# A retention layer and a mixture of experts: gate projection per token from rounded parts, gate multiplied in before the transposition, pads one expert at a time, q k v weights first

**Profile.** How to read it: one execution, slowest core, us unless ns; L and a number is a source line. 1 busy time by engine, 2 the same in 40 slices (tenths; PEclk the granted TensorE clock), 3 DMA queues, 4 the chain that set the end, 5 groups by cost and what they waited for, 6 DMA issues and landing times.

```text
span 1401.2 us, 47611 instructions
## 1 busy us (share of the span) xinstructions
PE 1224.1 (87%) x17760; PEld 1022.1 (73%) x17760; DVE 946.2 (68%) x2819; ACT 613.4 (44%) x1820; POOL 586.7 (42%) x552
## 2 busy tenths in 40 slices
PE   0799999999999999999999999999977876999990
PEld 0677877787787778778777877777766755998780
DVE  3567678768867876877687778878835522447766
ACT  0333343343334334333433343343336654887770
POOL 0222332344344434434443543444436672555550
PEclk9999999999999999999999999999989997999995
DMA  7850010122223212111211211114246464559968
GB/s 182 181 158 10 16 23 17 33 77 70 63 66 89 69 33 66 47 40 41 64 49 40 60 50 44 40 43 120 67 134 180 144 204 130 160 185 307 305 201 296
DMA packets 157699, 143.79 MB, mean 103 GB/s; under 512 B 47955, under 2 KB 146334, under 8 KB 157470
## 3 DMA queue, kind: packets, MB, share of 16 engines
q1 hardware_dynamic: 143649, 102.92, 26.3%
q0 software_dynamic: 13824, 37.83, 7.3%
HBM read 77.59 MB, written 63.04 MB: 100 GB/s over the span
## 4 chain that ended last, share of the span: by engine, by line
PE 58%; DVE 16%; issue 8%; ACT 8%; SPq 3%; POOL 3%; DMA 2%; DVEq 1%; ACTq 0%; POOLq 0%
PE so_bank L697 9%; PE bank L589 8%; PE bank L554 7%; PE bank L582 6%; PE bank L495 6%; PE so_bank L643 4%; PE bank L706 4%; ACT q_split L767 3%; DVE qk_rot L966 3%; PE so_bank L622 3%; DVE qk_rot L970 3%; PE bank L534 3%; DVE qk_cos L968 2%; ACT qk L756 2%; PE so_bank L682 2%
## 5 line engine op out<-in xcount | busy, mean ns | idle before, releaser
L1308 POOL TENSOR_TENSOR rstd<-var_eps,half_neg 128x1 f32<-128x1 f32 x128 | 77.9, 608 | 526.6 <-DVE var_eps L885 526.6
L1330 POOL TENSOR_TENSOR gn_pow<-gn,half_neg 128x16 f32<-128x16 f32 x64 | 189.2, 2956 | 72.4 <-DVE gn L1029 72.4
L1374 POOL DMA_INDIRECT y_rows<-tile_y,tile_dest x160 | 157.7, 985 | 144.5 <-ACT tile_y L847 74.0
L697 PE MATMUL so_bank<-tile_xT,tile_w 128*128 128x128 f32 x1280 | 174.9, 280 | 21.5 <-ACT tile_w L832 10.2
L697 PEld LDWEIGHTS so_bank<-tile_xT,tile_w 128*128 128x128 f32 x1280 | 156.6, 193 | 32.6 <-issue 17.6
L774 ACT ACTIVATE squares<-so_bank 128x528 f32<-128x528 f32 x64 | 39.1, 611 | 276.0 <-PE so_bank L643 276.0
L1339 POOL DMA_INDIRECT slot_rows<-stage,slot_i x128 | 132.9, 1038 | 34.0 <-issue 34.0
L589 PE MATMUL bank<-xnT,wg 128*128 128x128 f32 x1024 | 144.6, 285 | 1.6 <-issue 1.6
L495 PE MATMUL bank<-wqk,xnT_r 128*128 128x512 f32 x384 | 109.8, 417 | 26.5 <-DVE base L931 24.5
L554 PE MATMUL bank<-wo,gated 128*64 128x256 f32 x1024 | 126.4, 388 | 6.2 <-DVE gated L998 3.3
L582 PE MATMUL bank<-xn2T,ws 128*128 128x128 f32 x1024 | 131.3, 282 | 0.5 <-ACT xn2T L780 0.5
(11 more groups left out here) (171 smaller groups left out, 2511.3 us busy)
## 6 DMA issues: line engine op xcount, KB each, us to landing
tile_x<-slot_rows SPq DMA_DIRECT2D x160, 128.5 KB, 2.5
stage<-xn_rows SPq DMA_DIRECT2D x64, 256.0 KB
picked<-y_rows SPq DMA_DIRECT2D x32, 512.0 KB, 5.5
stream<-in_L_attn_x_dram SPq DMA_DIRECT2D x8, 1024.0 KB, 5.4
xn_rows<-xn SPq DMA_DIRECT2D x64, 128.0 KB, 1.7
out_dram<-stream SPq DMA_DIRECT2D x16, 512.0 KB
w<-in_L_ffn_We_dram SPq DMA_DIRECT2D x40, 128.0 KB, 3.0
tab<-table_rotary_dram SPq DMA_DIRECT2D x8, 512.0 KB, 4.0
```

The costliest lines, as they stand in the source:

```text
L697: mm = pe.matmul(h_psum[:, m * P:(m + 1) * P], tile_w[t % 2][:, m, k, :], tile_xT[t % 2][:, k, :], start=(k == 0), stop=(k == 1))
L1308: pool.tensor_tensor(rstd[:, w:w + 1], var_eps[:, w:w + 1], half_neg[:, 0:1], ALU.pow).then_inc(ready, 1)
L1330: pool.tensor_tensor(gn_pow[:, :], gn[:, 2, :], half_neg[:, :], ALU.pow)\
L1374: pool.indirect_dma_start(out=y_rows, out_offset=bass.IndirectOffsetOnAxis(ap=tile_dest[:, t % 8:t % 8 + 1], axis=0), in_=tile_y[t % 4][:, ...
```

**Timings so far.**

| What | Value |
|---|---|
| Time, median of 3 runs | 1404.07 us (1400.66 to 1406.93) |
| The profiled execution's own time | 1403.01 us |
| Its span | 1401.2 us |
| PE busy | 1224.1 us, 87% |
| DVE busy | 946.2 us, 68% |
| ACT busy | 613.4 us, 44% |
| POOL busy | 586.7 us, 42% |

**Reference program.**

```python
g = x @ Wg + bg                                    # x is the normed input, Wg is 256 x 512
qk = einsum(qr, kr) * mask;  qk = qk / clip(abs(qk.sum(-1)), 1)
out = einsum(qk, vr)
out = (out - mu) / sqrt(var + 1e-05)               # per head of 32 values
out = silu(g) * out.reshape(B, S, H * head_dim)
x = x + out @ Wo + bo
x = x + experts(layernorm(x)) + shared(layernorm(x))
```

**Change tried.** The gate goes through the same split product as q, k and v: two terms (four products) before the transposition of `xn2`, the third (two products) behind it. Its result is laid out by token, so VectorE multiplies `normed` by `gate_silu` before the transposition, and ScalarE copies the transposed product to `gated`. The weights of q, k and v and of the gate get semaphores of their own; q, k and v are prepared first, the gate's weights after the first block's remainder. The blank areas are written during blocks 10 and 12; the pads of an expert are issued two per block (first part) and one every second tile (second part), where all sixteen were issued together. The second expert matrices are loaded in two transfers near the end of the blocks.

```diff
 # TensorE, slot
-                    gate(range(3))
+                    if not some(i):
+                        pe.wait_ge(q["wg_ready"], 1)
+                    split_product(bank[1][:, :], xnT_r, wg, q["xnT_left"], i + 1, terms=((0, 0), (0, 1)))
...
-                    gate(range(3, 4)).then_inc(q["gT_ready"], 1)
+                    split_product(bank[1][:, :], xnT_r, wg, q["xnT_left"], i + 1, terms=((1, 0),))\
+                        .then_inc(q["gT_ready"], 1)
...
-            pe.wait_ge(q["w_in"], 16 * W_DMAS)
             pe.wait_ge(q["setup_dve"], 1)
             slot(0, 0, tail=False)
+            pe.wait_ge(q["w_in"], 96)
 # ScalarE, slot, between q_split and the last copy of qkT
+                if tail:
+                    act.wait_ge(q["nT_ready"], t + 1)
+                    if some(t):
+                        act.wait_ge(q["wo_ready"], t)
+                    act.activation(gated[:, :, :], bank[2][:, :].rearrange("p (m n) -> p m n", m=4), ACT.Copy)\
+                        .then_inc(q["nT_taken"], 1)
...
-                    for m in range(2):
-                        act.activation(gate_silu[:, u % 2, m, :], bank[1][:, m * P:(m + 1) * P], ACT.Silu)
-                    for m in range(2, 4):
-                        for x in range(2):
-                            a = act.activation(gate_silu[:, u % 2, m, half(at(m, x))],
-                                               bank[1][:, m * P + x * Q:m * P + (x + 1) * Q], ACT.Silu)
+                    act.activation(gate_silu[:, 0:D], bank[1][:, 0:D], ACT.Silu)
+                    for x in range(2):
+                        a = act.activation(gate_silu[half(1 - x), D:512], bank[1][half(x), D:512], ACT.Silu)
 # VectorE, slot
-                                      .broadcast_to([P, 4, 4, VD]), ALU.mult).then_inc(q["normed_ready"], 1)
+                                      .broadcast_to([P, 4, 4, VD]), ALU.mult).then_inc(q["norm_step"], 1)
+                    dve.wait_ge(q["norm_step"], t + 1)
+                    dve.wait_ge(q["gT_taken"], t + 1)
+                    dve.tensor_tensor(normed[:, :], normed[:, :], gate_silu[:, :], ALU.mult).then_inc(q["normed_ready"], 1)
...
-                    dve.tensor_tensor(gated[:, :, :], bank[2][:, :].rearrange("p (m n) -> p m n", m=4),
-                                      gate_silu[:, 1 - u % 2, :, :], ALU.mult).then_inc(q["nT_taken"], 1)
 # VectorE, preparation
-            dve.wait_ge(q["w_in"], 16 * W_DMAS)
-            for whole, last in ((wqk_f, lastqk), (wv_f, lastv), (wg[:, :, :], lastg)):
+            dve.wait_ge(q["wqkv_in"], 240)
...
             left_of_xnT(0)
+            dve.wait_ge(q["wg_in"], 80)
+            shifted(wg_f, lastg).then_inc(q["g_shifted"], 1)
+            dve.wait_ge(q["g_rounded"], 1)
+            dve.tensor_tensor(wg[:, 1, :, :], wg_f, wg[:, 0, :, :].bitcast(F32), ALU.subtract).then_inc(q["wg_ready"], 1)
 # SyncE
-                if t == B * (CH0 + 2) + 1:
-                    pads(0)
+                if B * (CH0 + 1) <= t < B * (CH0 + 2):
+                    for e in range(2):
+                        pad(0, 2 * (t - B * (CH0 + 1)) + e)
...
-                if t == 50:
-                    pads(1)
+                if 50 <= t < 50 + 2 * E and t % 2 == 0:
+                    pad(1, (t - 50) // 2)
```

More of the change, by code:

```diff
@@ L167, in build @@
             wv = sa("wv", [P, 2, 2, 512], F32R)
-            below2 = sa("below2", [P, E // 2, D])
+            wg = sa("wg", [P, 2, 2, 512], F32R)
             wqk = sa("wqk", [P, 2, 2, 512], F32R)
-            wg = sa("wg", [P, 2, 512])
             wo = sa("wo", [P, 4, D])
             ws13 = sa("ws13", [P, 2, 512])
+            normed = sa("normed", [P, H * VD])
+            gated = sa("gated", [P, 4, P])
             tab = sa("tab", [P, 2, 2, 512])
@@ L190, in build @@
             val = sa("val", [P, H, VW])
-            gate_silu = sa("gate_silu", [P, 2, 4, P])
+            gate_silu = sa("gate_silu", [P, 512])
             probs = sa("probs", [P, 4, 4, Q])
             squares = sa("squares", [P, 4, 4 * VW])
-            normed = sa("normed", [P, H * VD])
-            gated = sa("gated", [P, 4, P])
             kv_new = sa("kv_new", [P, 2, 2, PW])
@@ L227, in build @@
         group_lt = cst[:, C_LT:C_LT + G * G].rearrange("p (g k) -> p g k", g=G)
-        names = """const_in rot_in x_in w_in b_in expert_in brow_in part_out bias_in be_in
+        names = """const_in rot_in x_in wqkv_in wg_in w_in b_in expert_in brow_in part_out bias_in be_in
             setup_step parts_ready setup_dve setup_pool
-            xnT_ready xnT_taken xnT_left w_shifted w_rounded
+            xnT_ready xnT_taken xnT_left w_shifted w_rounded v_centred v_rounded g_shifted g_rounded wg_ready
             qk_ready qk_taken v_ready v_taken gT_ready gT_taken qkT_ready
@@ L235, in build @@
             rot_step rot_ready ln1_step ve1_ready rstd1_ready xn_ready gn_step gn_ve_ready gn_pow_ready
-            normed_ready ln2_step ve2_ready qsplit_ready qcopy_ready rstd2_ready bias_e_zero xn2_ready
+            norm_step normed_ready ln2_step ve2_ready qsplit_ready qcopy_ready rstd2_ready bias_e_zero xn2_ready
             route_step shift_ready exp_ready picks_ready slot_step slots_ready
-            tile_step pads_ready padded tiles_ready second_in bias_e_in
+            tile_step pads_ready padded tiles_ready second_in w2_in bias_e_in
             t_x_ready t_x_taken t_w1_ready t_w3_ready t_h_ready t_h_silu t_h_taken t_y_ready t_y_taken
@@ L250, in build @@
         blk = ctx.enter_context(nc.Block())
-        W_DMAS, B_DMAS, LAST = 26, 4, D - 1
-        wqk_f, wv_f = (below2[:, 4 * a:4 * a + 4, :].rearrange("p e n -> p (e n)").rearrange("p (k n) -> p k n", k=2)
-                       for a in range(2))
+        B_DMAS, LAST = 4, D - 1
+        wqk_f, wv_f, wg_f = (below13[:, 2 * a:2 * a + 2, :, :].rearrange("p e k n -> p e (k n)") for a in range(3))
         brows = squares[0:E + 2, :, :].rearrange("p a n -> p (a n)")[:, 0:D]
         bres = normed[0:E + 2, 0:D]
-        bpart = gate_silu[0:E + 2, :, :, :].rearrange("p a m n -> p (a m n)").bitcast(BF16)[:, 0:3 * D]\
+        bpart = gate_silu[0:E + 2, :].bitcast(BF16)[:, 0:3 * D]\
             .rearrange("p (k n) -> p k n", k=3)
@@ L322, in _ @@
                                          (wqk_f[:, :, D:512], lastqk[:, D:512], Wk, bk),
[L323 to L328, removed]
+                                         (wv_f, lastv, Wv, bv), (wg_f, lastg, Wg, bg)):
+                landed = q["wqkv_in" if src is not Wg else "wg_in"]
+                sp.dma_start(last, src[LAST, :].partition_broadcast(P)).then_inc(landed, 16)
+                sp.dma_start(dst[:, 0, :], src[0:P, :]).then_inc(landed, 16)
+                sp.dma_start(dst[0:112, 1, :], src[P:P + 112, :]).then_inc(landed, 16)
+                sp.dma_start(dst[112:127, 1, :], src[P + 112:LAST, :]).then_inc(landed, 16)
+                sp.dma_start(dst[127:128, 1, :], bias.rearrange("(a n) -> a n", a=1)).then_inc(landed, 16)
+            rot = rotary.rearrange("(c p) (a n) -> c p a n", p=P, a=2)
+            sp.dma_start(tab[:, 0, :, :], rot[0]).then_inc(q["rot_in"], 16)
             for dst, src in (
@@ L335, in _ @@
                              allow_slow_non_contiguous=True).then_inc(q["w_in"], 16)
[L337 to L340, removed]
+            sp.wait_ge(q["rot_in"], 16)
+            sp.dma_start(tab[:, 1, :, :], rot[1]).then_inc(q["rot_in"], 16)
             sp.wait_ge(q["parts_ready"], 1)
@@ L347, in _ @@
                 .then_inc(q["bias_in"], 16)
[L348 to L355, removed]
             sp.wait_ge(q["x_in"], 16)
@@ L379, in expert_weights, with pad @@
                         .then_inc(q["expert_in" if e < EW else "second_in"], 16)
-                if e < E // 2:
-                    sp.dma_start(w2[:, e, :], We2[e]).then_inc(q["expert_in"], 16)
             STAGE_AT = (12, 15, 18, 22) + tuple(range(36, 51, 3))
+            pad_reg = [sp.alloc_register(f"pad{u}") for u in range(2)]
             at_reg = [sp.alloc_register(f"row{u}") for u in range(4)]
[L387 to L395, removed]
+            def pad(j, e):
+                if e == 0:
+                    sp.wait_ge(q["pads_ready"], j + 1)
+                sp.reg_load(pad_reg[e % 2], pad_at[0:1, j, e:e + 1])
+                at = sp.snap(pad_reg[e % 2], min_val=0, max_val=SLOTS - P)
+                sp.dma_start(slot_rows[bass.ds(at, P), 0:D], pad_x[:, :]).then_inc(q["padded"], 16)
+                sp.dma_start(slot_ids[bass.ds(at, P), D:D + 1], pad_id[:, j * E + e:j * E + e + 1],
+                             allow_slow_non_contiguous=True).then_inc(q["padded"], 16)
             def load_tile(t):
@@ L424, in send_out, with spare_area @@
                 sp.dma_start(out_pos[g // 2][:, h:h + 4, :], stream[:, 4 * g:4 * g + 4, :]).then_inc(q["out_done"], 16)
+            slot_ids = slot_rows.bitcast(I32)
+            def spare_area(j):
+                at = slice(PART_PAD[j], PART_PAD[j] + E * P)
```

(79 more changed lines are left out.)

**Outcome.** New time over old: 1.0124, so slower.

The changed kernel takes 1419.28 us (median of 4 runs, 1415.94 to 1421.00), the kernel before, with one more run on the same chip, 1402.37 us. The ratio is 1.0124, with a 95% interval of 1.0072 to 1.0176: slower by about 1.2%. The profiled executions span 1417.4 and 1401.2 us, 16.2 us apart.

The account below looks back on a forecast made before the run. The prediction took each slot to be bound twice, by TensorE's sum and by a loop through VectorE. Its terms, 41 for the slots, minus 22 for the pads, minus 9 at the start, gave plus 10: 1413 us, between 1378 and 1428.

Parts of the forecast that it names:

- a loop through VectorE: In the 64 slots: gate multiplication ahead of the transposition of normed lengthens the loop about 0.65 us in 63 slots, plus 41.
- the start: Before the slots: first projection no longer waits for the last weights (8.48 us transfer), less gate preparation; about minus 9 us.
- the pads: Second part's sixteen pads, a 20.7 us TensorE gap: issued one by one between loads they fit in, minus 21 to 23.
- the strongest way to the other side: Slots: VectorE's loop has 0.65 us of slack in most, so only the 31 us count: 1373 us; no separate chance given.
- TensorE's saving: Gate products ahead of the transposition of xn2: about 0.6 us less a slot, but that transposition waits for VectorE anyway.
- the sum: Whole kernel: slots 41, pads minus 22, start minus 9, or plus 10 us: 1413 us.

**Why the prediction was right, and where it was off.**

It said 1413 us, a little slower; the measured time is 1419.28 us, and the ratio's interval lies above 1. (1413 is 10 us above the profiled execution's 1403 us; above the median of 1404.07 us it would be 1414.)

**The main cause, a loop through VectorE: shown.** The changed kernel is slower because VectorE's multiplication by the gate now stands ahead of the transposition of `normed`, on a loop between VectorE and TensorE that sets the length of each slot: the 63 slots grew by 38.6 us, more than the start and the pads gained. The prediction said that TensorE, 87% busy, is not the only limit, because the transpositions of `normed` and `xn2` start 0.15 and 0.07 us after VectorE has made their inputs; that the multiplication lengthens each slot by about 0.65 us, 41 us in all; and that ScalarE's copy of the transposed product gives nothing back. An ordinary slot grew from 14.84 to 15.48 us, so the slack of 0.65 us in most slots, which it named as the strongest way to the other side, is not there. With that multiplication alone moved into an idle stretch of VectorE, everything else of the change kept, the kernel took 1379.4 us instead of 1419.3, an ordinary slot 14.77 us and the 63 slots 40.6 us less.

The size of 0.65 us is less than the prediction's own terms give (0.68 us plus a wait). The operation takes 0.72 us from start to start, and moving it shortened the ordinary slot by 0.71. The rest of the change gave 0.07 us a slot back, where the prediction had nothing: from the start of the transposition of `normed` to the output projection it takes 1.40 us with ScalarE's copy and took 1.50 with VectorE's multiplication there. That the 0.07 us come from this was not tried by itself.

**TensorE's saving lies in a wait: shown; its size was off.** The prediction reckoned 0.6 us of TensorE saved in each slot. Ahead of the transposition of `xn2`, four wide products take 1.20 us (L501) where twelve narrow ones took 1.60 in the same view of the kernel before:

```profile
664.64 1.60 PE L589 MATMUL bank<-xnT,wg 128*128 128x128 f32 x12
```

Over the whole span the gate's products keep TensorE busy for 122.7 us instead of 144.6, or 0.34 us less in each slot. That miss did not matter, as the transposition behind these products waits for VectorE's second norm. With two products less there, the kernel took 1417.3 us, and TensorE waited 28.8 us longer; with the same two moved behind that transposition it took 1436.3. The same 0.47 us of TensorE work in each slot cost 2 us at one place, which is within the spread of the runs, and 19 at the other.

The Trainium skill's page Perfetto Trace Analysis, section Identifying the Most-Contended Engine, advises to optimize the engine with the highest occupancy first. It warns that for TensorE the busy share of the matmuls says little about its distance to the roofline, and names the share of the weight loads as one of two measures to take instead. This case agrees with the warning so far: TensorE was 86% busy with matmuls in the changed kernel, and less of its work ahead of `xn2` brought nothing. By the advice TensorE still comes first there, but with its weight loads, 68%, it is level with VectorE's 67%; here the measurement decides, as one VectorE operation at another place brought 40 us. VectorE's share hardly told the two kernels apart: 67% (948.8 of 1417.4 us) and 69% (941.8 of 1370.6).

**The pads: right in kind, mis-sized.** The prediction held that the pads, issued one by one between the loads of tiles, "should fit in", for 21 to 23 us. The gap ahead of expert tile 50 did go, 22.2 us, but 3.6 us came back between tiles 50 and 70, so the term measured 18.6 us between the two traces. With the pads spread on the kernel before and nothing else changed, the kernel took 1383.7 us, 16 us less than the 1399.5 timed beside it, and the same 20 tiles took longer by 4.4 us. The reason that the trace offers is SyncE's queue (SPq), which issues the rows of two tiles and a pad in turn (the changed kernel's timeline; the second and third line are the transfers of a pad):

```profile
1188.99 1.29 SPq L399 DMA_DIRECT2D tile_x<-slot_rows  x2
1191.00 0.35 SPq L383 DMA_DIRECT2D slot_rows<-pad_x  x1
1191.54 0.36 SPq L384 DMA_DIRECT2D slot_rows<-pad_id  x1
1192.75 1.30 SPq L399 DMA_DIRECT2D tile_x<-slot_rows  x2
```

The thirteen rounds from 1177.58 to 1225.86 us take 3.3 to 4.3 us, 3.7 in the mean, and TensorE needs two tiles in 3.3 (1.65 each once nothing is missing), so the rows loaded ahead run out now and then. In the chain of waits the queue's work follows piece on piece from 1186.1 to 1212.4 us, up to the load of a tile's rows that TensorE then waits for. That the queue is the reason was read from the trace and not tried by itself.

**The start: near in size, by another way.** Nine us were reckoned for a first projection that no longer waits for the last weights; the first copy of q and k came 7.4 us earlier. In the chain of waits the first slot then hangs on the queue that issues those last weights all the same:

```profile
17.68 6.94 SPq L335
24.67 1.03 SPq L339
26.19 3.64 issue
29.83 0.43 DVE xnT_r L1065
30.25 1.33 DVE below L928 x2
31.61 1.06 ACT wg L810
```

The issue of `gate_w` (L335) holds the queue for 6.94 us, and the bias parts that VectorE waits for ahead of the first block's remainder are issued only behind it; the gate's preparation (L928, L810) follows. No run had this part alone.

**What the sum left out.** The last slot's tail grew as the others did (1.3 us from the last copy of q and k to the first expert tile), and tiles 0 to 49 took 1.9 us more, whose cause stays open. With the terms as measured, -7.4 + 38.6 + 1.3 + 1.9 - 22.2 + 3.6 + 0.4 gives the 16.2 us between the two spans; the prediction had +10. The slots came out 2.4 us below their term, the pads and the start together 5 us short of theirs.

**What to carry to other kernels.**

Where two engines hand each other work in every step, find out for each wait which side arrives last before pricing a change: an operation inserted on the side that arrives last can cost its whole length in each step (here 0.71 of 0.72 us), and a saving on the other side becomes idle time (28.8 of 30 us). An operation whose inputs are ready early can be folded into them (here the norm factors into the gate) and put where its engine waits anyway. Transfers that are spread out to close a gap still take their turn in the queue: compare a round of the queue with a round of the engine it feeds (here 3.7 and 3.3 us).

**What the runs showed of the hardware that was not expected.**

Single slots in both kernels were 1.4 to 3.5 us longer than their like, with a lower granted clock of TensorE. In the changed kernel the slot that ends near 271 us took 18.05 us where the slots in the same position of the next two chunks took 16.35. Stretches of 3 us around it (the stretch, its length, busy us and instructions of TensorE, its weight loads, VectorE, ScalarE and GpSimd, then the granted clock, DMA share and GB/s):

```profile
255.00:258.00 3.00, 2.29 (x57) 1.76 (x55) 2.44 (x8) 1.22 (x4) 0.00 (x0) 1.00 1.03 138
258.00:261.00 3.00, 2.02 (x41) 1.42 (x43) 2.12 (x6) 0.92 (x3) 0.00 (x0) 0.90 0.43 84
261.00:264.00 3.00, 3.00 (x24) 1.81 (x27) 1.11 (x4) 0.00 (x0) 0.55 (x1) 0.53 0.02 6
264.00:267.00 3.00, 2.76 (x102) 2.13 (x103) 2.32 (x8) 0.61 (x1) 1.09 (x2) 1.00 0.02 5
```

TensorE had been busy 2.29 and 2.02 of 3 us, then ran for most of a stretch at the lower of its two levels (1.2 GHz; a mean of 0.53 of full speed). The kernel before had such a slot too, 18.42 us where its like takes 14.93, after 1.22 busy us of 3. They are few and fall in either kernel (3.5 us in one slot before, 1.7 and 1.4 in two after), so they do not carry the difference, but one of them is as large as some terms of the sum.
